# Who turns the attention probabilities in eight ticks at the borders of the halves

## What was changed

A function `moved(first, closing, s)` now tells for each tick who turns the probabilities. The last two ticks of the first iteration and the first two ticks of the closing iteration of each half, eight ticks in all, go by VectorE and transfers like the middle iterations. The statistics, until now four tiles and the moments in ticks 1 and 3 of the first iteration, are spread: two tiles in ticks 1, 2 and 3 of the first iteration and in tick 0 of the closing one, with the moments in ticks 2 and 0.

```diff
+MOVED_TICKS = KVH * TICKS - 4
+        def moved(first, closing, s):
+            return not (first and s <= 1 or closing and s >= 2)
+
         def turns(half, s, closing):
-            return (2 * half + int(closing)) * TICKS + s + 1
-        def moves(m, s):
-            return m * TICKS + (s + 1)
+            return half * 4 + (s + 1)
+        def moves(half, g, s):
+            return half * MOVED_TICKS + (g * TICKS + (s - 1))
...
# SyncE, iteration (move_probs now takes half, g, s)
-                if not first:
-                    move_probs(m, 2)
+                move_probs(half, g, 2)
                 sp.wait_ge(wkv_lo_ready, it + 2)
                 load_wo(0, g_next)
-                if not first:
-                    move_probs(m, 3)
+                move_probs(half, g, 3)
...
# SyncE, closing iteration
                 load_piece(h, 0)
+                move_probs(h - 1, LAST, 0)
                 sp.wait_ge(piece_lo_ready, h * PIECES + 1)
                 load_piece(h, 1)
+                move_probs(h - 1, LAST, 1)
...
# GpSimd
-                    if moments_of is not None and s >= 2:
-                        inverse_root(2 * moments_of + s - 2)
+                    if moments_of is not None and s == 3:
+                        inverse_root(2 * moments_of)
+                    if h is not None and s == 1:
+                        inverse_root(2 * h + 1)
...
# ScalarE
-                    if inner:
-                        move_probs(m, s)
+                    if moved(first, closing, s):
+                        move_probs(half, group, s)
...
-                    if not inner:
+                    if not moved(first, closing, s):
                         act.wait_ge(probs_turned, turns(half, s, closing))
                         act.wait_ge(attn_done, tick0 + s)
                         nc.scalar.copy(prob_t[:, :], soft_ps[:, :]).then_inc(probs_copied, 1)
...
# VectorE
-            def group_stats(j):
+            def group_stats(j, tiles=range(GT)):
...
+                    by_moves = moved(first, closing, s)
...
-                    if inner:
+                    if by_moves:
                         turn_probs(tick0 + s)
...
-                    if outputs and inner:
+                    if outputs and by_moves:
                         add_output(done_half, done_it, done_g, 1)
-                    if inner:
+                    if by_moves:
                         turn_own_probs(tick0 + s)
...
-                    if first and pair == 1:
-                        group_stats(2 * (half + 1) + g)
-                        moments(2 * (half + 1) + g)
+                    if first and s == 1:
+                        group_stats(2 * (half + 1), (0, 1))
+                    if first and s == 2:
+                        group_stats(2 * (half + 1), (2, 3))
+                        moments(2 * (half + 1))
+                    if first and s == 3:
+                        group_stats(2 * (half + 1) + 1, (0, 1))
+                    if closing and s == 0:
+                        group_stats(2 * h + 1, (2, 3))
+                        moments(2 * h + 1)
...
# TensorE
-                    if not inner:
+                    if not moved(first, closing, s):
                         pe.wait_ge(probs_done, n + 1)
                         for t in range(GT):
                             done = nc.tensor.transpose(soft_ps[:, t * P:(t + 1) * P], soft_v[:, t * P:(t + 1) * P],
                                                        eye[:, :])
...
-                    if inner:
-                        pe.wait_ge(probs_own, moves(m, s))
-                        pe.wait_ge(probs_moved, moves(m, s) * MOVED)
+                    if moved(first, closing, s):
+                        pe.wait_ge(probs_own, moves(half, group, s))
+                        pe.wait_ge(probs_moved, moves(half, group, s) * MOVED)
                     else:
                         pe.wait_ge(probs_copied, turns(half, s, closing))
```

More of the change, by code:

```diff
@@ L373, in load_wkv, with move_probs @@
                 sp.dma_start(raw[:, 0, :], wkv[bass.ds(g * P, P), :]).then_inc(wkv_landed, 16)
-            def move_probs(m, s):
-                sp.wait_ge(probs_blocked, moves(m, s))
+            def move_probs(half, g, s):
+                sp.wait_ge(probs_blocked, moves(half, g, s))
                 for q, k in pairs_of_quads[:FROM_SP]:
@@ L384, in move_values, with iteration @@
                     sp.dma_start(value_block(g, k, q), from_quad(1, q, k)).then_inc(v_moved, 16)
-            def iteration(half, it, g_next, m=None):
-                first = m is None
+            def iteration(half, it, g, g_next, first=False):
                 restart = first and half == 1
                 if not first:
-                    move_probs(m, 0)
+                    move_probs(half, g, 0)
                 if restart:
@@ L396, in iteration @@
                 if not first:
-                    move_probs(m, 1)
+                    move_probs(half, g, 1)
                 sp.wait_ge(wo_lo_ready[0], it + 1)
@@ L479, in _ @@
             for half in range(HALVES):
-                iteration(half, half * KVH, 1)
+                iteration(half, half * KVH, 0, 1, first=True)
                 with sp.Fori(0, INNER) as g:
-                    iteration(half, g + (half * KVH + 1), g + 2, g + half * INNER)
+                    iteration(half, g + (half * KVH + 1), g + 1, g + 2)
                 closing_iteration(half * KVH + LAST, half + 1)
@@ L672, in swap, with move_probs @@
                 nc.scalar.copy(swapped[D // 2:D, u % 2, :], ps[0:D // 2, :]).then_inc(swap_done, 1)
-            def move_probs(m, s):
-                act.wait_ge(probs_blocked, moves(m, s))
+            def move_probs(half, g, s):
+                act.wait_ge(probs_blocked, moves(half, g, s))
                 for q, k in pairs_of_quads[FROM_SP:]:
@@ L687, in copy_gates @@
                 if k == 0:
-                    act.wait_ge(probs_moved, moves(HALVES * INNER - 1, TICKS - 1) * MOVED)
+                    act.wait_ge(probs_moved, moves(HALVES - 1, LAST, 1) * MOVED)
                 if k == 1:
@@ L706, in gate_exponential, with iteration @@
                 nc.scalar.activation(weight, weight, ACT.Exp).then_inc(gate_exp, 1)
-            def iteration(half, it, first=False, closing=False, m=None):
+            def iteration(half, it, group, first=False, closing=False):
                 tick0 = it * TICKS
@@ L711, in iteration @@
                 ending = h == HALVES
-                inner = m is not None
                 for s in range(TICKS):
@@ L817, in _ @@
             for half in range(HALVES):
-                iteration(half, half * KVH, first=True)
+                iteration(half, half * KVH, 0, first=True)
                 with act.Fori(0, INNER) as g:
-                    iteration(half, g + (half * KVH + 1), m=g + half * INNER)
-                iteration(half, half * KVH + LAST, closing=True)
+                    iteration(half, g + (half * KVH + 1), g + 1)
+                iteration(half, half * KVH + LAST, LAST, closing=True)
             copy_gates(0)
@@ L856, in group_stats @@
                     dve.wait_ge(y_added, [KVH * TILES, KVH * TILES, NIT * TILES - GT, NIT * TILES][j - 4])
-                for t in range(GT):
+                for t in tiles:
                     if j < GROUPS and t % 2 == 0:
@@ L1024, in finish, with iteration @@
                                                op0=ALU.mult, op1=ALU.add).then_inc(final_done, 1)
-            def iteration(half, it, first=False, closing=False, m=None):
+            def iteration(half, it, first=False, closing=False):
                 tick0 = it * TICKS
@@ L1030, in iteration @@
                 ending = h == HALVES
-                inner = m is not None
+                inner = not first and not closing
                 for s in range(TICKS):
@@ L1078, in iteration @@
                         times_cos(units[0], owner)
-                    if outputs and not inner:
+                    if outputs and not by_moves:
                         add_output(done_half, done_it, done_g, 0)
@@ L1175, in _ @@
                 with dve.Fori(0, INNER) as g:
-                    iteration(half, g + (half * KVH + 1), m=g + half * INNER)
+                    iteration(half, g + (half * KVH + 1))
                 iteration(half, half * KVH + LAST, closing=True)
```

## What the kernel has to compute

```python
# x, ctx: 32 sequences x 64 tokens x 512; 32 query heads, 8 key/value heads, D = 128
q = rope(layernorm(x) @ Wq);  k = rope(ctx @ Wk);  v = ctx @ Wv
scores = einsum('bhqd,bhkd->bhqk', q, k) / sqrt(D)       # mask, then
attn   = softmax(scores, axis=-1)
o = einsum('bhqk,bhkd->bhqd', attn, v)
x = x + tanh(g_xattn) * (o @ Wo)
h = layernorm(x)
gate = scatter(softmax(top_k(h @ Wq_w.T @ keys.T, 16)))  # 64 experts of rank 8
x = x + tanh(g_ffn) * ((h @ A_w.T) * gate) @ B_w.T * 2
```

## The kernel as it stood

| | before |
|---|---|
| time, median of 3 runs | 1180.81 us |
| the profiled execution, and its span | 1182.11 us, 1180.2 us |
| TensorE matmul busy | 1156.9 us, 98% |
| VectorE busy | 891.1 us, 76% |
| ScalarE, GpSimd busy | 439.0 us, 37%; 468.6 us, 40% |
| share of TensorE in the chain of waits | 87% |
| the transposes of the probabilities on TensorE (line 1484) | 64, 9.6 us busy |
| the statistics pass of VectorE (line 860) | 32, mean 682 ns |
| longest waits of TensorE in the whole span | 14.0 us once, for the first normalised tile; then 1.9 us in two waits for the gates, 1.8 us in two for rotated queries |

### One profiled run, no edit

How to read it: one execution, slowest core, us unless ns; L and a number is a source line. 1 busy time by engine, 2 the same in 40 slices (tenths; PEclk the granted TensorE clock), 3 DMA queues, 4 the chain that set the end, 5 groups by cost and what they waited for, 6 DMA issues and landing times.

```text
span 1180.2 us, 22173 instructions
## 1 busy us (share of the span) xinstructions
PE 1156.9 (98%) x7604; PEld 951.5 (81%) x7604; DVE 891.1 (76%) x1693; ACT 439.0 (37%) x692; POOL 468.6 (40%) x278
## 2 busy tenths in 40 slices
PE   5999999999999999999999999999999999999998
PEld 4788888888888888888888888888888888887787
DVE  7878778777778777778778777777777777688763
ACT  4543334333333434354443434243433334532220
POOL 5552535344344424376354424253443434421000
PEclk9999999999999999999999999999999999999999
DMA  8421222222222222222212222222222222110011
GB/s 252 155 68 33 74 57 56 55 69 54 70 55 53 58 51 70 67 83 77 74 41 54 58 51 70 56 71 58 56 54 68 55 70 55 44 40 4 36 38 70
DMA packets 157018, 76.05 MB, mean 64 GB/s; under 512 B 140080, under 2 KB 140208, under 8 KB 156848
## 3 DMA queue, kind: packets, MB, share of 16 engines
q1 hardware_dynamic: 121152, 68.84, 20.6%
q10 hardware_dynamic: 35056, 4.55, 2.3%
q0 software_dynamic: 768, 2.10, 0.6%
HBM read 55.69 MB, written 4.19 MB: 51 GB/s over the span
## 4 chain that ended last, share of the span: by engine, by line
PE 87%; DVE 4%; SPq 3%; POOL 2%; issue 2%; ACT 1%; DMA 1%; ACTq 0%; DVEq 0%; POOLq 0%
PE proj_ps L1244 15%; PE proj_ps L1246 14%; PE proj_ps L1245 14%; PE y_ps L1244 10%; PE y_ps L1245 10%; PE y_ps L1246 10%; PE soft_ps L1436 5%; PE attn_ps L1517 5%; SPq L384 1%; SPq L357 1%; PE attn_ps L1260 1%; POOL swapped L532 1%; DMA resid<-x_dram 1%; DVE stats L860 1%; POOL c_lo L494 0%
## 5 line engine op out<-in xcount | busy, mean ns | idle before, releaser
L532 POOL TENSOR_TENSOR swapped<-swapped,sin_t 128x512 f32<-128x512 f32 x160 | 234.5, 1466 | 528.5 <-ACT swapped L672 528.4
L1244 PE MATMUL proj_ps<-x_hi,wq_hi 128*128 128x512 f32 x512 | 207.4, 405 | 0.6 <-issue 0.3
L1244 PE MATMUL y_ps<-wo_hi,o_hi 128*128 128x512 f32 x512 | 200.4, 391 | 0.2 <-DVE resid L958 0.2
L1246 PE MATMUL proj_ps<-x_hi,wq_lo 128*128 128x512 f32 x512 | 200.3, 391 | 0.0
L1245 PE MATMUL proj_ps<-x_lo,wq_hi 128*128 128x512 f32 x512 | 199.5, 390 | 0.0
L1246 PE MATMUL y_ps<-wo_hi,o_lo 128*128 128x512 f32 x512 | 199.3, 389 | 0.0
L1245 PE MATMUL y_ps<-wo_lo,o_hi 128*128 128x512 f32 x512 | 199.2, 389 | 0.0
L787 ACT CAST o_hi<-attn_ps 128x512 fp32r<-128x512 f32 x128 | 68.7, 589 | 296.5 <-PE attn_ps L1517 296.5
L958 DVE SCALAR_TENSOR_TENSOR resid<-y_ps,gate_gain,resid 128x512 f32<-128x512 f32 x128 | 95.3, 745 | 73.3 <-PE y_ps L1246 73.3
L671 ACT COPY swapped<-proj_ps 64x512 f32<-64x512 f32 x160 | 93.4, 584 | 140.5 <-PE proj_ps L1246 136.4
L925 DVE TENSOR_TENSOR q_rot<-proj_ps,swapped 128x512 f32<-128x512 f32 x128 | 88.4, 690 | 43.9 <-DVE proj_ps L909 25.0
(11 more groups left out here) (140 smaller groups left out, 1853.8 us busy)
## 6 DMA issues: line engine op xcount, KB each, us to landing
raw<-wo_dram SPq DMA_DIRECT2D x32, 512.0 KB, 3.4
raw<-wq_dram SPq DMA_DIRECT2D x30, 512.0 KB, 3.3
raw<-wkv_dram SPq DMA_DIRECT2D x15, 512.0 KB, 3.4
v_tok<-straight SPq DMA_DIRECT2D x372, 16.0 KB
prob_t<-straight SPq DMA_DIRECT2D x336, 16.0 KB, 1.8
raw<-ctx_t_dram SPq DMA_DIRECT2D x8, 512.0 KB, 6.3
out_dram<-q_rot SPq DMA_DIRECT2D x16, 256.0 KB, 2.0
prob_t<-straight ACTq DMA_DIRECT2D x240, 16.0 KB, 1.9
```

Of the source, the lines that this page charges most:

```text
L532: nc.gpsimd.tensor_tensor(swapped[:, u % 2, :], swapped[:, u % 2, :], sin_t[:, g * GROUP:(g + 1) * GROUP], ALU.mult).then_inc(sin_done, 1)
L1244: nc.tensor.matmul(ps, l_hi, r_hi, start=begin and i == 0, stop=False)
L1246: done = nc.tensor.matmul(ps, l_lo, r_hi, start=False, stop=end and i == len(parts) - 1)
```

## Expected

TensorE, busy 98% of the span, was taken to set the end. 1180.8 - 3.9 (transposes gone) + 0.6 (waits for late queries) = 1177.5 us; predicted 1177.4 us, range 1176.0 to 1179.6.

## Timing with the edit

Change in run time: +0.55%.

The changed kernel takes 1187.90 us (median of 5 runs, 1187.24 to 1188.58) against 1181.39 us before (5 runs, 1180.74 to 1182.33): 0.55% slower, ratio 1.0055 with a 95% interval of 1.0044 to 1.0066. The profiled execution has a span of 1186.1 us against 1180.2 us.

A forecast was written before the change was run, and what follows sets the result against it.

The forecast's parts named there:

- TensorE gives up the transposes, worth 0.49 us a tick.: Border ticks of the halves: without transposes a tick falls from 16.51 to 16.02 us; eight ticks gain 3.9 us.
- Statistics and moments make the next tick's softmax late, and a rotated query may then come late for its bank.: After late statistics: softmax 0.7 us late (first closing tick 1.7), up to 0.3 us waiting at four places, 0.6 in all.
- VectorE idles 4 to 5 us in these ticks, so the load fits.: Border ticks: the turn adds about 1.9 us a tick to VectorE, which fits its idle time in most of them.
- ScalarE loses eight copies, which lie beside the path.: Border ticks: ScalarE drops eight copies that lie beside the path; no time was counted for this.
- The strongest way to the other side: one slowed pass of VectorE more in each of the four ticks that start late, 1.6 us of waiting at each.: Four ticks: one more slowed VectorE pass each, TensorE waits 1.6 us each, 6.4 in all, 1183.3 us; slower over 0.2%: 0.06.

## Review

### Why the prediction was wrong

I forecast 1177.4 us with a range of 1176.0 to 1179.6 us; 1187.9 us was measured, against 1181.4 us before.

- *TensorE gives up the transposes, worth 0.49 us a tick.* Right in size for an undisturbed tick: closing tick 0 of both halves and tick 2 of the second half's first iteration went from 16.51 or 16.52 us to 16.02 us. Tick 2 of the first half's first iteration gained 0.94 us, as two statistics passes stand ahead of it now and not four with the moments. But the trace shows only 2.4 us of gain outside the lossy ticks, not 3.9 us, and 0.45 us of it in ticks that the edit doesn't touch. Two of the eight ticks are the lossy ones, and the last tick of the first iterations takes 0.11 and 0.15 us more than before.
- *Statistics and moments make the next tick's softmax late, and a rotated query may then come late for its bank.* The place was right, the size was not: four waits of 0.35 to 0.38 us, 1.5 us in all where I allowed up to 0.3 us each and 0.6 us together. The softmax of closing tick 1 began 1.5 us late, about as forecast (1.7 us); that the late softmax would also run into a slowed pass was not in this step.
- *VectorE idles 4 to 5 us in these ticks, so the load fits.* VectorE's time did suffice: its turning passes alone, put into closing tick 1, cost 0.6 us, within the noise of the two kernels.
- *ScalarE loses eight copies, which lie beside the path.* This is the step that failed. ScalarE gains issues for the copies that it loses, and I gave its five issues no price at all. They take 3.48 us of its queue in closing tick 1, ahead of work that TensorE waits for.
- *The strongest way to the other side: one slowed pass of VectorE more in each of the four ticks that start late, 1.6 us of waiting at each.* The pass came in all four: the multiplication by the inverse row sums took 1.72 or 1.73 us there, against 0.69 us before. It did not cost 1.6 us at each. In the last tick of the two first iterations TensorE waited 0.35 us. In closing tick 1 it made the issues start 1.0 us later, so it is a part of the cause there. Normalising passes were slowed as well (3.05 us instead of 1.76 us in the kernel with closing tick 1 back on TensorE), which explains part of the waits in the following ticks. The forecast of 1183.3 us for this case was still 4.6 us too low, since it too had no price for the issues.

The main cause, as measured: in tick 1 of the closing iterations ScalarE issues five transfers ahead of the copy for the third rotation, two casts and x_hi, the high part of the newly normalised and turned tokens. VectorE needs x_hi to make the low part, x_lo, for which TensorE's product with the values waits. The tick's softmax starts 1.5 us late behind the new statistics of tick 0, and one of its passes takes 1.0 us longer. So the issues run from 9.4 to 12.9 us after the tick's first matmul, while before the change ScalarE made that copy 9.6 us after it. x_hi comes 3.4 us later against TensorE's work, VectorE idles 3.39 us for it, and TensorE waits 1.58 us for x_lo in the first half and 2.64 us in the second. VectorE ends the tick behind, and the next tick waits too. The two closing ticks 1 and the two ticks behind them lose 7.67 us, against 2.4 us gained elsewhere. About 1.3 us of the 7.67 us come from a lower clock of TensorE after the longest wait, told below.

The long waits for x_lo need both parts, the issues and the late start, and each was removed. With the turn of that tick given back to TensorE the kernel took 1183.0 us (4.9 us less), and the waits were gone; 2.49 of the 7.67 us stayed, in the ticks behind, where the spread statistics put GpSimd's inverse root ahead of a long subtraction and two normalising passes of VectorE ran beside both (3.05 us in place of 1.76 us). Five issues of the same shape put back there, with nothing for VectorE, brought 3.0 us of it again; VectorE's passes put back brought 0.6 us. With two issues fewer on ScalarE the kernel took 1185.4 us (2.5 us less). With the statistics where they had been and all issues in place it took 1184.0 us, the issues started 2.5 us earlier against TensorE, and the four ticks lost only 0.39 us in place of 7.67 us; that gain was partly paid at the first iterations, where three ticks cost 3.5 us more and two 1.25 us less. How the 2.5 us divide between the late softmax and the slowed pass was not tried by itself: where only the closing statistics went back, the second half had 0.3 us of the first and 1.0 us of the second, and TensorE still waited 2.15 us.

Behind the last score group 0.59 us more is lost. SyncE issues twelve transfers of values and then 32 for the expert weights, one after another, and ScalarE waits for the last of them before it splits the attention output. The twelve took 7.71 us to issue before and 8.63 us after. SyncE's queue in the changed kernel:

```profile
1044.00 8.63 SPq L389 DMA_DIRECT2D v_tok<-straight  x12
...
1052.67 16.36 SPq L362 DMA_DIRECT2D raw<-b_t_dram  x32
```

and ScalarE behind it:

```profile
1070.50 2.00 ACT L637 CAST c_hi<-raw 128x1024 fp32r<-128x1024 f32 x2 [2.55 <-DMA raw<-b_t_dram]
```

TensorE then waits 0.70 us for o_lo, a wait that it did not have there before. Why the same issues take longer was not tried. But the traces show that the end follows it. The last of the 32 transfers is issued 9.22 us after the last score group's start before the change and 10.13 us after it now. In the other kernels that are longer at the end (by 0.8 to 1.3 us) it is 10.28 to 10.90 us, and in the one that is 0.4 us shorter, with only the closing statistics back, 9.13 us; there SyncE began the twelve transfers 16.1 us before the last score group, against 14.2 to 14.9 us in all the others.

### What to carry to other kernels

When work moves from one engine to transfers, price the issues too, here 0.6 to 0.7 us each on the queue of the engine that issues them, and ask in each tick what stands behind them in that queue: inside the loop the same five issues cost nothing, though they delay the copy behind them (in one tick its input was ready at 376.79 us, the issues ended at 377.59 us and the copy began at 377.77 us), and the tick still lasts 16.02 us without a wait of TensorE. In the last tick of the second half's first iteration the copy even came 2.5 us later than before the change, and the tick grew by 0.15 us only. In the closing tick they began late and had x_hi behind them. And where an engine starts later, look at what runs beside it at the new time: 0.3 to 1.5 us of lateness moved one pass beside GpSimd's work and added 1.0 us. Idle time summed over a tick says little: VectorE had 3.4 us of it in the very tick in which TensorE waited for VectorE.

### What the runs showed that I had not expected

After the 2.64 us wait in closing tick 1 of the second half TensorE's granted clock fell. Windows of the changed kernel (us, busy us of each engine, granted clock, DMA share, GB/s):

```profile
1036.00:1038.90 2.90, 0.28 (x2) 0.01 (x1) 1.41 (x3) 1.95 (x3) 2.90 (x3) 1.00 0.00 0
1038.90:1040.40 1.50, 1.48 (x16) 1.32 (x16) 1.47 (x3) 0.00 (x0) 1.50 (x1) 0.70 0.00 0
1040.40:1042.40 2.00, 2.00 (x35) 1.84 (x33) 2.00 (x3) 1.07 (x2) 0.98 (x1) 0.50 0.00 0
1042.40:1044.00 1.60, 1.60 (x8) 1.34 (x7) 1.53 (x6) 0.00 (x0) 0.00 (x0) 0.84 0.00 0
```

0.50 is the lower of its two levels, 1.2 GHz. The product with the values took 1.59 us in place of 1.16 us there and the score group behind it 1.97 us in place of 1.15 us. From the start of that product to the start of the fourth projection matmul behind the score group passed 4.47 us (1038.92 to 1043.39), against 3.13 us in the kernel with three issues, where the clock stayed at 1.00: 1.3 us of the 4.39 us that this tick and the next lose. It fell as well after the 2.15 us wait of the kernel with only the closing statistics back (0.78 and 0.72 in the windows behind it), and stayed at 1.00 after the 1.87 us wait of the kernel with the five issues alone and after the 1.42 us wait with three issues. So where TensorE waits this long, the wait costs more than itself.
